# Attention stage of a decoder layer: scores issued bank by bank between half units, maxima of the next heads three units ahead

**Trace summary.** The page is one execution under the profiler, slowest core; times in us unless marked ns, Lnnn a source line. Parts: engine busy times, 40 slices in busy tenths (PEclk is TensorE's granted clock), DMA queues, the critical chain, the costliest instruction groups (busy, mean ns, idle before and its releaser), DMA issues.

```text
span 1466.3 us, 21537 instructions
## 1 busy us (share of the span) xinstructions
PE 1337.1 (91%) x8911; PEld 1059.5 (72%) x8911; DVE 948.9 (65%) x1447; ACT 644.2 (44%) x927; POOL 118.4 (8%) x180
## 2 busy tenths in 40 slices
PE   7787658998879999998999999999999999999997
PEld 5454426665655555455889889999999999999996
DVE  5999966686777777774666565454555545555465
ACT  4577563334337777785333233232222322222232
POOL 4000020000403322321000000000000000000000
PEclk9998978999899999998999999999999999999999
DMA  4000001000451212220200001010000101000001
GB/s 130 1 1 1 0 0 33 0 1 30 132 167 44 55 44 55 54 71 2 87 1 1 1 1 40 19 58 1 30 29 1 58 1 30 30 15 15 1 15 43
DMA packets 35984, 47.60 MB, mean 32 GB/s; under 512 B 8360, under 2 KB 23184, under 8 KB 35888
## 3 DMA queue, kind: packets, MB, share of 16 engines
q1 hardware_dynamic: 33392, 43.70, 9.9%
q0 software_dynamic: 960, 1.73, 0.5%
q10 hardware_dynamic: 1536, 0.81, 0.2%
HBM read 35.47 MB, written 10.49 MB: 31 GB/s over the span
## 4 chain that ended last, share of the span: by engine, by line
PE 50%; DVE 2%; issue 0%; DMA 0%; ACT 0%; DVEq 0%
PE PS L2319 24%; PE PS L2306 24%; PE PS L120 1%; PE PS L2131 1%; PE PS L112 0%; PE PS L2097 0%; PE PS L2119 0%; DVE X L2417 0%; DVE r_st L2177 0%; DVE r_on L2194 0%; DVE r_on L2174 0%; DVE X L2186 0%; PE PS L2125 0%; DMA x_b1r<-L_ffn_e_b 0%; DVE x_mid L2409 0%
## 5 line engine op out<-in xcount | busy, mean ns | idle before, releaser
L2319 PEld LDWEIGHTS PS<-x_w,x_mid 128*128 128x128 f32 x3072 | 402.6, 191 | 21.0
L2319 PE MATMUL PS<-x_w,x_mid 128*128 128x256 f32 x3072 | 408.6, 283 | 0.0
L2306 PE MATMUL PS<-x_h,x_w 128*128 128x512 f32 x1536 | 402.6, 398 | 0.3 <-ACT x_b L2364 0.3
L2362 ACT ACTIVATE x_g<-PS,x_b 128x512 f32<-128x512 f32 x256 | 176.5, 690 | 504.8 <-PE PS L2306 504.5
L2306 PEld LDWEIGHTS PS<-x_h,x_w 128*128 128x128 f32 x1536 | 274.4, 191 | 47.7 <-issue 1.3
L2409 DVE CAST x_mid<-x_g 128x512 fp32r<-128x512 f32 x256 | 109.1, 426 | 304.4 <-ACT x_g L2362 303.7
L1961 DVE TENSOR_REDUCE a_M<-PS 128x2 f32<-128x1024 f32 (+1 forms) x144 | 170.5, 1222 | 56.0 <-PE PS L1684 47.9
L2411 DVE TENSOR_TENSOR x_mid<-x_g,x_mid 128x512 fp32r<-128x512 f32 x256 | 177.2, 692 | 8.8
L1901 ACT ACTIVATE f_parts<-PS 128x512 f32<-128x512 f32 x224 | 120.3, 599 | 43.3 <-PE PS L1737 24.6
L1760 PE MATMUL PS<-f_parts,aV 128*32 128x256 f32 (+1 forms) x960 | 74.8, 393 | 0.0
L495 DVE TENSOR_TENSOR_SCAN qh<-decay,qh 128x1024 f32<-128x1024 f32 x32 | 73.0, 2280 | 0.0
(11 more groups left out here) (344 smaller groups left out, 1569.2 us busy)
## 6 DMA issues: line engine op xcount, KB each, us to landing
x_raw<-L_ffn_e_w SPq DMA_DIRECT2D x32, 512.0 KB, 3.8
qk_parts<-f_parts SPq DMA_DIRECT2D x16, 512.0 KB, 2.9
aK<-qk_parts SPq DMA_DIRECT2D x96, 64.0 KB, 2.7
aQ<-qk_parts SPq DMA_DIRECT2D x96, 64.0 KB, 2.6
X<-x SPq DMA_DIRECT2D x4, 512.0 KB, 5.0
out<-X SPq DMA_DIRECT2D x4, 512.0 KB, 2.9
O<-itok_BxSx SPq DMA_DIRECT2D x2, 256.0 KB, 6.3
c_Kblk<-L_attn_Wv ACTq DMA_DIRECT2D x1, 256.0 KB, 5.6
```

The lines of the kernel that those rows point to most:

```text
L2306: last = e.matmul(PS[:, f % 2, :], w1[n % 2][u][:, kt, f * P:(f + 1) * P], self.rows(v, k)[:, kt, :], start=m == 0 and kt == 0, stop=m == ...
L2319: last = e.matmul(out, mid[u][:, f % RM, t * P:(t + 1) * P], w2[n % 2][v][:, f, :], start=f == 0 and m == 0 and t % 2 == 0, stop=f == NF - ...
L2362: e.activation(g[s % RG][:, :], PS[:, f % 2, :], ACT.Gelu, bias=b1[:, n, f:f + 1]).then_inc(A.sem, 1)
```

**Starting point.**

- device time, median of 3: 1468.0 us (1467.99 to 1468.73)
- the profiled execution's own time: 1467.99 us
- its span in the profile: 1466.3 us
- PE busy: 1337.1 us (91%)
- DVE busy: 948.9 us (65%)
- ACT busy: 644.2 us (44%)
- POOL busy: 118.4 us (8%)

**Computes.**

```python
# B, S, D = 2, 1024, 256; H = 16; hd = 16; q, k, v: (B, H, S, hd)
scores = jnp.einsum('bhqd,bhkd->bhqk', q, k) / hd ** 0.5
causal = jnp.tril(jnp.ones((S, S), dtype=bool))
scores = jnp.where(causal, scores, -jnp.inf)
attn = jax.nn.softmax(scores, axis=-1)
o = jnp.einsum('bhqk,bhkd->bhqd', attn, v).transpose(0, 2, 1, 3).reshape(B, S, D)
a = o @ Wo + bo + x
```

**Modification.** The scores are issued one bank at a time. A full unit is cut in two: its half on the upper rows follows one bank, the half on the lower rows the next. The diagonal units start with the upper rows too. Three units of group g+2 are issued ahead instead of one. The turn comes three banks after the last unit. The rows of the turn are copied as two by ScalarE and two by VectorE (before: three and one), and the places of the sums of products are counted in banks. Filler matmuls are issued before the first unit of a group and, in the last steady group, at three places.

```diff
-        NU, AHEAD = len(UNITS), 1
+        NU, AHEAD = len(UNITS), 3
...
-        NS = NB_ // 2
-        UNITS_AT = {1: (1,), 2: (2, 3), 3: (4,), 4: (5,), 5: (6,), 6: (7,), 7: (8, 9), 8: (10,), 9: (11,), 10: (12,), 11: (13,), 12: (14, 15), 13: (16,),
-                    14: (17,), 17: (18,)}
-        TURN_AT, ROWS_AT = 16, (33, 34, 35)
-        PV_AT = [(3, 4), (5, 6), (6,), (8, 8), (9, 10), (11, 12), (13, 14), (16, 17), (18, 19), (19,)]
-        O_AT = (15, 5)
+        UNIT_AT = {3: 3, 4: 4, **{FIRST_FULL + n: 6 + 2 * n for n in range(8)}, 13: 22, 14: 23, 15: 25, 16: 26, 17: 28, 18: 30, 19: 33, 20: 35}
+        TURN_AT, ROWS_AT = 31, (31, 32)
+        PV_AT = [(8, 9), (12, 13), (14,), (17, 18), (19, 20), (23, 24), (27, 28), (34, 35), (38, 39), (40,)]
+        O_AT = (14, 5)
...
-        AR = self.steps("a_ar", ["low", "high0", "high"])
+        AR = self.steps("a_ar", ["low", "high"])
+        VR = self.steps("a_vr", ["low", "high"])
         C0 = self.steps("a_zero", ["M", "nmp", "ones0", "ones1", "vs0"])
         C = self.steps("a_pool", ["s0", "t1", "s1", "s2", "zlow", "vs", "s7", "t8", "s8", "zhigh", "s9"])
...
                 rows_of = lambda r2: slice(HALF * r2, HALF * r2 + HALF)
-                def unit_start(m, u):
+                def unit_start(m, u, spare=None):
                     n = n_half * (m // 2 + 1)
                     if u == 0:
+                        if spare is not None:
+                            e.wait_ge(VC.sem, VC.at(f"c{NU - 2}", m - 1))
+                            warm(4, spare)
                         e.wait_ge(s_k[0][m % 2], n)
                         e.wait_ge(s_q[0][m % 2], n)
                         if m >= 2:
                 def unit_full(m, u, r2, g, slot):
                     kind, t, s = UNITS[u]
                     q = m % 2
                     last = e.matmul(PS[:, ring(g, slot) + r2, :], Q[q][rows_of(r2), s, tile(t)], K[q][rows_of(r2), s, 0:BLK], start=True, stop=True)
-                    if r2 == 1:
+                    if r2 == 0:
                         last.then_inc(SC.sem, 1)
                 def unit_diagonal(m, u, g, slot):
...
                 e.wait_ge(self.FV.sem, self.FV.at("klo", NB - 1))
                 e.wait_ge(self.FA.sem, self.FA.at("v", NB - 1))
                 warm(4, 7)
-                turn(0, -1, NU - AHEAD + 1)
                 for u in range(AHEAD):
                     unit_start(1, u)
                     unit_diagonal(1, u, -1, NU - AHEAD + u + (u > 0))
+                    if u == 0:
+                        turn(0, -1, NU - AHEAD + 1)
                 for g in range(NG - 1):
-                    for c in range(NS):
-                        scores(g, 2 * c)
-                        scores(g, 2 * c + 1)
-                        for n in UNITS_AT.get(c, ()):
+                    for b in range(NB_):
+                        scores(g, b)
+                        for n, at in UNIT_AT.items():
                             m, u, slot = g + 1 + n // NU, n % NU, n - AHEAD + (n > NU)
-                            if m < NG:
-                                unit_start(m, u)
+                            if m < NG and b == at:
+                                unit_start(m, u, ring(g, slot))
                                 if UNITS[u][0] == "full":
-                                    for r2 in (0, 1):
-                                        unit_full(m, u, r2, g, slot)
+                                    unit_full(m, u, 1, g, slot)
                                 else:
                                     unit_diagonal(m, u, g, slot)
-                            else:
+                            elif m < NG and b == at + 1 and UNITS[u][0] == "full":
+                                unit_full(m, u, 0, g, slot)
+                        if b == TURN_AT and g + 1 < NG:
+                            turn(g + 1, g, NU - AHEAD + 1)
+                        if g + 2 == NG and b in (UNIT_AT[18], UNIT_AT[19], UNIT_AT[20]):
+                            if b == UNIT_AT[18]:
                                 e.wait_ge(VC.sem, VC.at(f"c{NU - 2}", g + 1))
-                                warm(2, ring(g, NU - AHEAD))
-                        if c == TURN_AT:
-                            turn(g + 1, g, NU - AHEAD + 1)
+                            warm(4, ring(g, NU - AHEAD))
                         for k in range(NQD):
-                            for half, at in enumerate(PV_AT[k]):
-                                if at == c:
-                                    pv(g, k, half)
-                                elif g and at == c + NS:
-                                    pv(g - 1, k, half)
+                            if b in PV_AT[k]:
+                                pv(g, k, PV_AT[k].index(b))
+                            if g and b + NB_ in PV_AT[k]:
+                                pv(g - 1, k, PV_AT[k].index(b + NB_))
                 def quad_scores(k):
                     for b in banks_of(k):
                         scores(NG - 1, b)
...
-                    if PV_AT[k][0] >= NS:
+                    if PV_AT[k][0] >= NB_:
                         quad_sums(NG - 2, k)
                 quad_scores(1)
                 e.wait_ge(s_r, n_r)
                 e.wait_ge(AR.sem, AR.at("high", NG - 1))
+                e.wait_ge(VR.sem, VR.at("high", NG - 1))
                 self.turn_sums(e, 0, range(2), FREE)
                 quad_scores(2)
                 quad_sums(NG - 1, 0)
...
                     self.f_values_copy(e, m, AF)
-                for x in range(3):
-                    row_part(0, x)
+                row_half(0, 0)
+                row_half(0, 1)
                 e.wait_ge(self.s_st, 16 * 4 * NB)
                 for g in range(NG - 1):
                     for b, (k, j) in enumerate(BANKS):
...
                     e.tensor_tensor(part_cols(1), nm[:, :, :, :], part_cols(0).bitcast(F32), ALU.subtract).then_inc(VP.sem, 1)
-                def row_part(m):
+                def row_halves(m):
                     e.wait_ge(ST.sem, ST.at("T", m))
-                    e.tensor_copy(*rows(m, 1, 0)).then_inc(VR.sem, 1)
+                    for h in range(2):
+                        e.tensor_copy(*rows(m, 1, h)).then_inc(VR.sem, 1)
                 def first_maxima(us):
                     for u in us:
                         maximum(0, u, -1, u - AHEAD)
...
                         maximum(g + 1, u, g, u - AHEAD)
                     max_parts(g + 1)
-                    row_part(g + 1)
                     if g + 2 < NG:
-                        for u in range(AHEAD):
-                            maximum(g + 2, u, g, NU - AHEAD + u + (u > 0))
+                        maximum(g + 2, 0, g, NU - AHEAD)
+                    row_halves(g + 1)
+                    if g + 2 < NG:
+                        for u in range(1, AHEAD):
+                            maximum(g + 2, u, g, NU - AHEAD + 1 + u)
                 self.weights_lo(e, 0, 0)
                 self.weights_lo(e, 0, 1)
```

More of the change, by code:

```diff
@@ L1517, in attend @@
         AO = self.steps("a_o", ["low", "high"])
-        AR = self.steps("a_ar", ["low", "high0", "high"])
+        AR = self.steps("a_ar", ["low", "high"])
         VC = self.steps("a_max", [f"c{u}" for u in range(NU)])
         VP = self.steps("a_parts", ["min", "hi", "lo"])
-        VR = self.steps("a_vr", ["low"])
+        VR = self.steps("a_vr", ["low", "high"])
         C0 = self.steps("a_zero", ["M", "nmp", "ones0", "ones1", "vs0"])
@@ L1663, in unit_start @@
                         e.wait_ge(AR.sem, AR.at("high", m - 1))
+                        e.wait_ge(VR.sem, VR.at("high", m - 1))
                     else:
@@ L1686, in unit_diagonal @@
                     if kind == "q3":
-                        for r2 in (0, 1):
+                        for r2 in (1, 0):
                             scores(r2, 0, s, TB * h + 3, 4 * P)
@@ L1721, in scores @@
                         e.wait_ge(AR.sem, AR.at("high", m))
+                        e.wait_ge(VR.sem, VR.at("high", m))
                     if m + 1 == NG and b >= 4:
@@ L1876, in _, with row_half @@
                 e.sem_inc(self.WA.sem, 1)
-                def row_part(m, x):
-                    r2, h = ((0, 0), (0, 1), (1, 1))[x]
-                    if x == 0:
+                def row_half(m, h):
+                    if h == 0:
                         e.wait_ge(ST.sem, ST.at("T", m))
-                    e.activation(*rows(m, r2, h), ACT.Copy).then_inc(AR.sem, 1)
+                    e.activation(*rows(m, 0, h), ACT.Copy).then_inc(AR.sem, 1)
                 def sums_out(m, h):
@@ L1906, in _ @@
                         if b in ROWS_AT:
-                            row_part(g + 1, ROWS_AT.index(b))
+                            row_half(g + 1, ROWS_AT.index(b))
                         if g + 2 == NG and b in (25, 28):
```

**Estimate beforehand.** The prediction took TensorE as the tightest engine of the attention stage (busy 37.2 of 40 us), VectorE and ScalarE close. Fillers 9, broken pairs 8, less 8 given back, made +9 us: 1477 us, range 1462 to 1490.

**Outcome.** New time over old: 1.0068, so slower.

| | before | after |
|---|---|---|
| device time, median | 1467.99 us (1466.86 to 1468.73, 4 runs) | 1478.57 us (1475.54 to 1479.17, 4 runs) |
| after / before | | 1.0068, 95% interval 1.0051 to 1.0086 |
| profiled execution: time, span | 1467.99 us, 1466.3 us | 1480.89 us, 1479.2 us |

The account below looks back on a forecast made before the run.

Parts of the forecast that it names:

- 34 fillers cost 13 us, 9 of them charged: TensorE, before each group's first unit and in the last steady group: 34 more filler matmuls, 13 us, 9 charged.
- broken pairs cost 8 us in seven groups: TensorE, from bank 22: score matmuls mostly stand alone, about eight broken pairs a group at 0.14 us, 8 us.
- The lone score: TensorE, from bank 22: one score matmul without partner, estimated at 0.24 us where a pair takes 0.34.
- the looser chain, the clock and three units ahead give back 8 us: Attention stage: fewer score waits for exponentials, fewer slow restarts, VectorE continuing over group edges; 8 us credited together.
- The sum: Whole attention stage: 9 + 8 - 8 = +9 us, giving 1477 us.

**Why the time came out as forecast though a step was wrong.**

**Main cause of the +10.6 us.** Without regard to the filler matmuls, the new order makes a steady group of the attention stage longer: 31.8 us (32.5 and 32.6 in two groups that wait for the load of K), against 29.7 us of the old order with four fillers a group too, both at 2.4 GHz. In six groups that is 192.2 against 178.7 us, 13.5 us. It lies in TensorE's busy time (182.5 against 169.0 us), while its idle time is 9.7 us in both. Some 3 us of that busy time are ten more fillers in the last of the six groups; the five groups with equal fillers take 160.3 against 148.7 us. The fillers themselves give time back: alone, added to the kernel before, they made it faster (1460.3 us against 1467.4 us measured beside it). So against the kernel before, the six groups lose only 5.8 us. The rest lies at the start of the stage: 1.3 us more from the first turn to the first exponential, and a first group that is 3.5 us longer at a clock of 0.84. (Another 2.3 us in the profiled execution stand ahead of the first turn, where runs vary by more than that, and by as much that execution is above its median.)

**Step "34 fillers cost 13 us, 9 of them charged": wrong in sign.** Taking them out of the changed kernel raised it from 1478.6 to 1489.3 us, and adding four per group to the kernel before lowered it by 7.1 us. Busy time of a filler was read as cost, though it stands in a wait. (Its size was too high as well: four in a row take 1.19 us, 0.30 each and not 0.39.) In the kernel before, TensorE waited 1.2 us for ScalarE at the end of each steady group; four fillers last 1.2 us and took the place of that wait. What they give is the clock. It stood in the profile before: a granted clock of 0.94 to 0.95 in each steady group, which with levels of 1.2 and 2.4 GHz is some 3 us a group at half speed. With the fillers, in the old order and in the changed one, every steady group has 1.00:

```profile
core 0: us, PE busy (x) PEld busy (x) DVE busy (x) ACT busy (x) POOL busy (x), PEclk, DMA share, GB/s
...
524.35:555.24 30.89, 28.57 (x290) 16.05 (x288) 23.26 (x22) 23.36 (x43) 10.14 (x13) 0.94 0.19 52
```

That line is a group of the kernel before; with the fillers alone the same group takes 29.7 us, 1.2 us less. The cost of losing the clock is larger in the changed kernel: a group at 2.4 GHz takes 31.8 us without fillers as well, one with the clock at 0.73 takes 38.6 us. The Trainium skill, "TensorE: Matmul & The Clock Gate", section "HAM oscillation — how this bites in real kernels", describes a loop that pays for a cold clock anew in each round, because a wait in each round lets it fall. The kernel before agrees: each of its six steady groups has a wait of 1.2 us and a clock of 0.94 or 0.95. The changed kernel without fillers agrees in part: of two neighbouring groups one had 0.73 and the other 1.00.

**Step "broken pairs cost 8 us in seven groups": right in kind, its size left open.** The forecast had eight broken pairs a group at 0.14 us each. With only banks 22 to 29 of the old order issued one by one, which breaks four pairs, the group grew from 29.7 to 30.4 us at the same clock: 0.17 us a pair, a little above the price. With pairs put back from bank 22 on in the changed kernel, seven of them, a group shrank from 31.8 to 31.3 us: 0.07 us a pair. There part of the gain did not come through, because from bank 22 to 24 TensorE is held up by the wait of a unit for its buffer, with pairs (2.53 us) as without (2.53 us). So the broken pairs cost 3.5 us in seven groups by one run, and eight of them would cost 9 us by the other, an estimate. The lone score was priced at 0.24 us, and the trace has 0.42, as the next sum of products starts only then; but a pair takes 0.43 us to a sum of products too. The same two runs moved by more than this in whole (10.1 us up and 5.0 us down), the first in part through the clock, so their times alone would have mis-sized the step.

**Step "the looser chain, the clock and three units ahead give back 8 us": the new order gave back nothing as a whole.** Idle time before the scores fell from 14.7 to 3.6 us, but before the diagonal units it rose from 3.1 to 12.7 us. Over the six steady groups TensorE idles 14.8 us in the kernel before and 9.7 us in the changed one, but just as little, 9.7 us, in the old order with fillers. So what went in waits went by the fillers, and the clock was held by them too. The looser chain does give 0.76 us a group between banks 6 and 22 (11.53 against 12.29 us); the edges of the group take more. The three units ahead give in the steady groups (31.8 against 32.3 us with one unit, both at a clock of 1.00) and take at the start. With one instead of three, the first exponential came 2.4 us sooner after the first turn, and the six groups were 7.8 us longer, some 3 us of it the 0.5 us a group and the rest with a lower clock (0.97 against 1.00); the whole took 1480.6 us. The forecast had nothing for the start of the stage. There the third unit issued ahead waits for VectorE's second copy of the rows and holds back the first scores, and the clock stays low for longer; the two together are 4.8 us in the profiled executions (1.3 and 3.5). The same order up to bank 22 ran 1.9 us faster there in a run that had a clock of 0.92 and not 0.84 in that group, so about that much is the clock.

**The sum** of +9 us met +10.6 us by luck. A cost of 9 that is a gain of 7 to 11, and a gain of 8 that did not come from the order, were balanced by costs that were not in the forecast: 4.8 us at the start, and about 1.5 us in each steady group (2.1 less the 0.5 to 0.7 of the broken pairs). Per group of 36 banks of scores, against the old order with fillers: 0.95 us more up to bank 6, 0.76 less from there to 22, 1.19 more from 22 to 24, 0.07 more to 30, and 0.56 more from 30 to the next group. The waits that stand there are 0.54 us of the third unit for ScalarE's copy of the rows, 0.68 us of a unit for its buffer, and in two groups 0.7 and 0.9 us for the load of K. No run moved these places alone, so it stays open how much each of them costs.

**What to carry to other kernels.**

Before you charge filler matmuls as work, read the granted clock of the stretch: a clock below 1.00 in a stretch that TensorE bounds is a price already paid, and 1.2 us of fillers, put where TensorE waited 1.2 us anyway, made a group 1.2 us shorter here. Do not read idle time before one group of rows alone: a wait that leaves the scores can come back before the units, so sum the idle time of the whole stretch. Compare two orders of issue only over stretches with the same clock, group by group, as one run can differ by several microseconds through the clock alone. And price the ramp of a pipeline by itself: work brought ahead of the first round has nothing to hide behind.

**What the runs showed that was not expected.**

- A lone score matmul on half the rows held TensorE as long as two on both halves would (0.42 us to the next sum of products, against 0.34 us from pair to pair and 0.43 us from a score with a half unit to the next sum of products: 547.74 to 548.17 in the changed kernel). In these rows a sum of products starts as late behind one score as behind a pair (0.43 us, 584.51 to 584.94 with pairs from bank 22 on in the changed kernel). That the change of tile is what takes the time fits this, but no run isolates it.

```profile
547.74 0.50 PE L1671 MATMUL PS<-aK,aQ 64*128 64x512 f32 x1
548.17 0.85 PE L1763 MATMUL PS<-f_parts,aV 128*32 128x384 f32 x8
```

- The clock of a group hangs on small things: the same changed kernel without fillers had neighbouring groups of 31.8 and 38.6 us, and putting scores and full units back into pairs, with the fillers in place, let it fall in four of the six steady groups.
